# Routed experts on one core: gathers issued ahead of older scatters, and two buffers for the scatter

**Profiler page.** How to read it: one execution, slowest core, us unless ns; L and a number is a source line. 1 busy time by engine, 2 the same in 40 slices (tenths; PEclk the granted TensorE clock), 3 DMA queues, 4 the chain that set the end, 5 groups by cost and what they waited for, 6 DMA issues and landing times.

```text
span 1245.4 us, 22494 instructions
## 1 busy us (share of the span) xinstructions
PE 1157.3 (93%) x6538; PEld 982.6 (79%) x6539; DVE 576.4 (46%) x1453; ACT 374.0 (30%) x940; POOL 392.9 (32%) x533
## 2 busy tenths in 40 slices
PE   8999999999999999994799999999989999999955
PEld 7867777777777777773677888888878888888844
DVE  0356666666666666658633333333233333333312
ACT  2234444444444444432511222212112122212201
POOL 1122222222232222221423344334333334333321
PEclk9899999999999999996899999999999999999978
DMA  9315555555555555556894333333873333333681
GB/s 340 128 57 182 183 177 183 184 178 178 179 180 180 180 182 182 179 183 233 255 333 88 67 67 59 60 67 67 251 216 64 66 67 61 59 65 67 201 253 26
DMA packets 51975, 184.59 MB, mean 148 GB/s; under 512 B 6900, under 2 KB 11508, under 8 KB 44150
## 3 DMA queue, kind: packets, MB, share of 16 engines
q1 hardware_dynamic: 36086, 147.13, 34.3%
q0 software_dynamic: 15872, 37.24, 16.4%
HBM read 102.52 MB, written 81.79 MB: 148 GB/s over the span
## 4 chain that ended last, share of the span: by engine, by line
PE 46%; DMA 26%; POOL 9%; ACT 7%; DVE 6%; issue 3%; SPq 2%; POOLq 0%; DVEq 0%; ACTq 0%
DMA cutting<-in_wpack 18%; PE bank L1098 8%; POOL blk_hl L474 8%; PE bank L1099 8%; PE bank L1102 8%; PE bank L1116 7%; ACT blk_hl L623 3%; PE bank L1120 3%; ACT ex L627 3%; DMA ring<-expert_parts 3%; PE bank L1065 3%; DMA rows_out<-acc,s_idx 3%; PE bank L1262 2%; PE bank L1108 2%; DMA h<-xn_rows,g_idx 2%
## 5 line engine op out<-in xcount | busy, mean ns | idle before, releaser
L1098 PE MATMUL bank<-ring,xnT_hl 128*128 x560 | 212.9, 380 | 15.2 <-DMA ring<-expert_parts 11.8
L1099 PE MATMUL bank<-ring,xnT_hl 128*128 x560 | 204.8, 366 | 0.0
L539 POOL DMA_INDIRECT rows_out<-acc,s_idx x70 | 112.3, 1605 | 212.1 <-DVE acc L1005 212.1
L474 POOL TENSOR_TENSOR blk_hl<-cutting,blk_hl 128x1408 fp32r<-128x1408 f32 x32 | 102.7, 3208 | 217.7 <-DVE mixw L862 211.0
L692 ACT ACTIVATE hT_hl<-bank 128x512 fp32r<-128x512 f32 x70 | 42.0, 600 | 360.9 <-PE bank L1109 360.9
L1102 PE MATMUL bank<-ring,xnT_hl 128*128 x560 | 135.9, 365 | 0.0
L1014 DVE TENSOR_TENSOR hT_hl<-bank,hT_hl 128x512 fp32r<-128x512 f32 x70 | 48.3, 691 | 177.2 <-ACT hT_hl L692 177.2
L1098 PEld LDWEIGHTS bank<-ring,xnT_hl 128*128 128x128 f32 x560 | 106.5, 190 | 27.8 <-issue 19.0
L1116 PE MATMUL bank<-ring,hT_hl 128*128 x420 | 116.3, 413 | 2.7 <-issue 1.9
L1099 PEld LDWEIGHTS bank<-ring,xnT_hl 128*128 128x128 f32 x560 | 106.7, 190 | 8.5
L1005 DVE COPY acc<-bank 128x512 f32<-128x512 f32 x70 | 48.4, 691 | 138.8 <-PE bank L1121 77.6
(11 more groups left out here) (242 smaller groups left out, 2183.5 us busy)
## 6 DMA issues: line engine op xcount, KB each, us to landing
expert_parts<-blk_hl SPq DMA_DIRECT2D x32, 1408.0 KB, 5.8
ring<-expert_parts SPq DMA_DIRECT2D x24, 1408.0 KB, 8.9
cutting<-in_wpack SPq DMA_DIRECT2D x32, 704.0 KB, 7.4
xn_rows<-xn SPq DMA_DIRECT2D x32, 256.0 KB, 4.7
rows_out<-acc SPq DMA_DIRECT2D x32, 256.0 KB, 3.8
ring<-expert_parts SPq DMA_DIRECT2D x8, 704.0 KB, 8.0
ring<-expert_parts SPq DMA_DIRECT2D x16, 224.0 KB, 8.9
fold<-in_WqT SPq DMA_DIRECT2D x3, 1024.0 KB, 9.0
```

The source lines that it names most:

```text
L474: nc.gpsimd.tensor_tensor(blk_hl[:, 1, :], blk_raw, part(blk_hl, 0), ALU.subtract).then_inc(c_lo, 1)
L539: pool.indirect_dma_start(out=out[:, :], out_offset=bass.IndirectOffsetOnAxis(ap=s_idx[:, 0:1], axis=0), in_=y_sb[:], in_offset=None, comp ...
L1098: MM(dst, x[0], w[0], start=start and n == 0, stop=False)
L1099: MM(dst, x[0], w[1], start=False, stop=False)
```

**Timings so far.**

| what | us |
|---|---|
| time, median of 3 runs | 1246.7 (1245.08 to 1247.02) |
| time of the profiled execution | 1247.1 |
| its span | 1245.4 |
| TensorE busy (PE) | 1157.3, 93% of the span |
| GpSimd busy (POOL) | 392.9, 32% |
| VectorE busy (DVE) | 576.4, 46% |
| ScalarE busy (ACT) | 374.0, 30% |

**Task.**

```python
def _L0_ffn_ref(x, gate_w, w1, w2, w3, sw1, sw2, sw3, expert_bias):
    scores = softmax(xf @ gate_w)
    _, sel = top_k(scores + expert_bias[None, :], 2)
    ...
    routed_in = xf[token_idx] * top_scores_sorted[:, None]
    h = silu(ragged_dot(routed_in, w1, counts)) * ragged_dot(routed_in, w3, counts)
    routed_out = ragged_dot(h, w2, counts)
    out = silu(xf @ sw1) * (xf @ sw3) @ sw2
    return out.at[token_idx].add(routed_out)
```

**Modification.** GpSimd issues each gather one scatter earlier: in the turn for tiles 2t and 2t+1 it now issues the scatters of 2t-4 and 2t-3 in place of 2t-3 and 2t-2, so four scatters instead of three are left for after the last gather. The scatter's rows and row numbers get a second buffer each (`y_other` lies where `tail` lay, which is no longer used then). VectorE's copy and GpSimd's copy of the row numbers wait for the scatter of two tiles before; the scatter's DMA alone still waits until the last one has landed.

```diff
+        tail_at = (nc.sbuf_base + 31) // 32 * 32
         tail = sb("tail", [SUMS + 4, DIM], f32r)
+        y_other = nc.alloc_sbuf_tensor_at("y_other", [P, DIM], f32, offset=tail_at)
...
-        s_idx = sb("s_idx", [P, 1], u32)
+        s_idx = [sb(f"s_idx{c}", [P, 1], u32) for c in range(2)]
...
-        xgT_hl, rgate, ract, rhT_hl, y_sb = xnT_hl, gate_t, act, hT_hl, acc
+        xgT_hl, rgate, ract, rhT_hl, y_sb = xnT_hl, gate_t, act, hT_hl, [acc, y_other]
...
-            def scatter(j, first=False):
+            def scatter(t, c, first=False):
+                j = 2 * t + c
                 if not first:
-                    pool.wait_ge(s_scatter, 16 * j)
-                nc.gpsimd.tensor_copy(s_idx[:], slot_idx[:, bass.ds(j, 1)]).then_inc(R["e_sidx"], 1)
+                    pool.wait_ge(s_scatter, 16 * (j - 1))
+                nc.gpsimd.tensor_copy(s_idx[c][:], slot_idx[:, bass.ds(j, 1)]).then_inc(R["e_sidx"], 1)
                 pool.wait_ge(R["e_sidx"], j + 1)
                 pool.wait_ge(R["e_ysb"], j + 1)
+                if not (first and c == 0):
+                    pool.wait_ge(s_scatter, 16 * j)
                 pool.sem_inc(s_issue, 1)
...
+            def slot_pair(t, first=False):
+                gather(t, 0)
+                scores(t - 1, 1)
+                scatter(t - 2, 0, first)
+                gather(t, 1)
+                scores(t, 0)
+                scatter(t - 2, 1, first)
...
-            scatter(0, first=True)
-            with pool.Fori(2, SLOT_TILES // 2) as t:
-                gather(t, 0)
-                scores(t - 1, 1)
-                scatter(2 * t - 3)
-                gather(t, 1)
-                scores(t, 0)
-                scatter(2 * t - 2)
+            slot_pair(2, first=True)
+            with pool.Fori(3, SLOT_TILES // 2) as t:
+                slot_pair(t)
             scores(SLOT_TILES // 2 - 1, 1)
-            for j in range(SLOT_TILES - 3, SLOT_TILES):
-                scatter(j)
+            for t in range(SLOT_TILES // 2 - 2, SLOT_TILES // 2):
+                for c in range(2):
+                    scatter(t, c)
...
-            def y_out(j):
+            def y_out(t, c, first=False):
+                j = 2 * t + c
                 dve.wait_ge(R["e_yps"], j + 2)
-                dve.wait_ge(s_scatter, 16 * j)
-                V.tensor_copy(y_sb[:], bank[4][:]).then_inc(R["e_ysb"], 1)
+                if not first:
+                    dve.wait_ge(s_scatter, 16 * (j - 1))
+                V.tensor_copy(y_sb[c][:], bank[4][:]).then_inc(R["e_ysb"], 1)
```

More of the change, by code:

```diff
@@ L530, in scores @@
                 nc.gpsimd.tensor_copy(score[c][:], slot_score[:, bass.ds(j, 1)]).then_inc(R["e_idx"], 1)
-            def scatter(j, first=False):
+            def scatter(t, c, first=False):
+                j = 2 * t + c
                 if not first:
-                    pool.wait_ge(s_scatter, 16 * j)
-                nc.gpsimd.tensor_copy(s_idx[:], slot_idx[:, bass.ds(j, 1)]).then_inc(R["e_sidx"], 1)
+                    pool.wait_ge(s_scatter, 16 * (j - 1))
+                nc.gpsimd.tensor_copy(s_idx[c][:], slot_idx[:, bass.ds(j, 1)]).then_inc(R["e_sidx"], 1)
                 pool.wait_ge(R["e_sidx"], j + 1)
                 pool.wait_ge(R["e_ysb"], j + 1)
+                if not (first and c == 0):
+                    pool.wait_ge(s_scatter, 16 * j)
                 pool.sem_inc(s_issue, 1)
-                pool.indirect_dma_start(out=out[:, :], out_offset=bass.IndirectOffsetOnAxis(ap=s_idx[:, 0:1], axis=0),
-                                        in_=y_sb[:], in_offset=None, compute_op=ALU.add).then_inc(s_scatter, 16)
+                pool.indirect_dma_start(out=out[:, :],
+                                        out_offset=bass.IndirectOffsetOnAxis(ap=s_idx[c][:, 0:1], axis=0),
+                                        in_=y_sb[c][:], in_offset=None, compute_op=ALU.add).then_inc(s_scatter, 16)
+            def slot_pair(t, first=False):
[5 more added lines that the diff above has]
+                scatter(t - 2, 1, first)
             gather(0, 0, first=True)
@@ L1015, in h_lo, with slot_pair @@
                                 part(rhT_hl, 0), ALU.subtract).then_inc(R["e_hlo"], 1)
+            def slot_pair(t, first=False):
+                h_lo(2 * t - 1)
+                gate(t, 0)
+                x_lo(2 * t + 1)
+                y_out(t - 1, 1, first)
+                h_lo(2 * t)
+                gate(t, 1)
+                x_lo(2 * t + 2)
+                y_out(t, 0)
             x_lo(0)
@@ L1022, in _ @@
             x_lo(2)
[L1023 to L1038, removed]
+            y_out(0, 0, first=True)
+            slot_pair(1, first=True)
+            with dve.Fori(2, SLOT_TILES // 2 - 1) as t:
+                slot_pair(t)
+            t = SLOT_TILES // 2 - 1
+            h_lo(2 * t - 1)
+            gate(t, 0)
+            x_lo(2 * t + 1)
+            y_out(t - 1, 1)
+            h_lo(2 * t)
+            gate(t, 1)
+            y_out(t, 0)
+            h_lo(2 * t + 1)
+            y_out(t, 1)
         @block.tensor
```

**After the run.** Faster: a run takes 1.1% less time than it did.

The changed kernel takes 1231.99 us (median of 5 runs, 1231.5 to 1239.59) against 1246.7 us before: a ratio of 0.989, 95% interval 0.986 to 0.991. The forecast was 1238.2 us, between 1235.5 and 1243.0: the direction was right, and the gain of 14.7 us was larger than the 8.5 us forecast.

What follows compares the result with a forecast made beforehand. TensorE was taken to bound the routed stage, idling only beside weight loads. 7 us from two loaded stretches plus 1.5 us at the end made 8.5 us: 1246.7 - 8.5 = 1238.2 us, between 1235.5 and 1243.0.

Steps and rivals of the forecast that it cites:

- gathers issued earlier: GpSimd's queue: one scatter fewer before each gather, so it goes out about one tile earlier; waits were 1 to 3 us each.
- the last load: Third stretch, late in the routed stage: gives nothing; TensorE waits 11.8 us for weights, which swallows whatever it gains ahead.
- the end: Last copy, in its own buffer, need not wait 4.63 us for the scatter before; 0.69 and 1.33 us overlap: 1.5 us.
- the two loaded stretches: Where expert weight loads fill the DMA engines: TensorE idles 3.8 and 5.0 us; 7 of 8.8 us counted as gain.
- the 8.5 us that the transposes wait for gathered rows: TensorE's transposes from 640 us on: this wait was taken as nearly all the idle time in the first two stretches.
- Taking the copy out of the chain of scatters: Scatters waited for the previous landing and VectorE's copy; the change removes the copy from that chain; no separate size given.
- The pile of scatters at the end: After the last weight load: four scatters instead of three drain, about 6.4 us apart, giving about 1250 us; slower had chance 0.03.

**Why the prediction named the place and missed the size.**

The forecast was that TensorE loses time only beside the loads of weights, that gathers issued earlier would give most of it back, that the last load would give nothing, and that the end gains 1.5 us: 8.5 us in all. Measured were 14.7 us, outside of the range. The place came out; the size of the gain did not, and neither did the belief that the new order by itself would bring it.

**The main cause of the gain, shown.** TensorE starts an undisturbed tile every 8.27 us, so what a group of tiles took beyond that is lost time. Beside the loads of experts 4 and 5 one scatter follows the other every 10.6 us. Before the change that lag reached TensorE, and eight tiles in two loaded stretches (tiles 3 to 6 and 32 to 37) cost it 5.9 + 6.8 = 12.7 us more than undisturbed ones. After it, in a profile of an execution near the median, they cost 0.0 + 1.6 us: with the new order and the second row buffer together the scatters may lag while TensorE goes on. With the loads of experts 4 to 7 left out of both kernels the gain shrank to 4.9 us, and no tile that has no load beside it became faster in any run.

**The step that failed is the size of the loss in the two loaded stretches.** The forecast took TensorE's idle time there (3.8 + 5.0 us) and counted 7 of 8.8 us. The spacing of the tiles shows 12.7 us lost, of which 11.1 came back. The stretches that were summed ended at 662 and 930 us, before the last slow tiles did; but even from the first of these tiles to the last, idle time understates the stall. The kernel before:

```profile
639.49:670.19 30.70, 26.27 (x130) 21.88 (x129) 8.57 (x15) 5.18 (x9) 10.07 (x17) 1.00 0.81 217
885.13:933.25 48.12, 43.09 (x216) 36.47 (x215) 14.47 (x25) 8.62 (x15) 15.34 (x26) 1.00 0.86 258
```

That is 4.43 + 5.03 = 9.46 us idle, at a granted clock of 1.00, where 12.7 us were lost. TensorE's timeline from the transposes of a tile whose rows came late to its up product:

```profile
660.34 0.66 PE L1262 MATMUL bank<-ident,h 128*128 128x128 f32 x4 [1.53 <-DMA h<-xn_rows,g_idx]
661.32 1.66 PE L1116 MATMUL bank<-ring,hT_hl 128*128 x6 [0.32 <-issue]
...
664.82 0.47 PE L1098 MATMUL bank<-ring,xnT_hl 128*128 x1 [0.67 <-issue]
```

And the same of an undisturbed tile:

```profile
686.73 0.60 PE L1262 MATMUL bank<-ident,xn 128*128 128x128 f32 x4
...
689.73 0.37 PE L1098 MATMUL bank<-ring,xnT_hl 128*128 x1
```

After the wait of 1.53 us the late tile still needs 4.48 us from its transposes to its up product, where the other needs 3.00. Of the 1.48 us between them 0.32 + 0.67 show as idle, and the 0.67 lay behind the end of the stretch that was summed (662 us). The Trainium skill (Perfetto Trace Analysis, section Identifying the Most-Contended Engine) says that matmul busy time is not a good measure of how close TensorE is to its roofline, because pipelined instructions look smaller in the trace. The page does not speak of stalls; in this trace busy time misleads there too, with 9.46 us idle against 12.7 us lost.

The waits were also laid to the wrong place. The forecast read nearly all of the 8.8 us of idle time as the 8.5 us that the transposes wait for gathered rows. TensorE's waits for rows from 640 to 940 us, kernel before (us in total, times, longest):

```profile
PE bank L1262 <- DMA h<-xn_rows,g_idx: 5.3, 3, 2.4
...
PE bank L1262 <- DMA xn<-xn_rows,g_idx: 1.0, 1, 1.0
```

Only 6.3 of the 8.5 us lie in the two stretches; the other 2.2 us stood beside the last load. The other idle time there, 3.2 us from the first of the slow tiles to the last, is short gaps for which the trace names no releaser, nearly all right behind late rows, as the two above.

**The order was thought to do it, with the buffers as a help: that was wrong as well.** With the new order alone the kernel took 1245.4 us (ratio 0.999, interval 0.997 to 1.002), with the buffers alone 1245.2 us (1.001, interval 0.999 to 1.004), with both 1232. The lag of the scatters reaches TensorE in two ways: through the gather that stands behind a scatter in GpSimd's queue, and through VectorE's copy, which cannot empty the PSUM bank before the only row buffer is free. With the order alone the waits for gathers vanished and TensorE waited 4.9 us for the copy; with the buffers alone it went on waiting for gathers, 7.7 us. The intervals do not exclude a gain of some 4 us by the order alone, or of 2 us by the buffers alone. The second buffer for the row numbers does not matter: without it the kernel took 1232.3 us.

**Taking the copy out of the chain of scatters did not speed the chain.** Before, each turn, from one scatter to the next, held the landing, the copy and two releases, and took 10.6 us; with the buffers alone each scatter was released by the landing itself, and a turn took 10.7 us. Why the landing then takes longer was not isolated; it fits a pace set by the DMA engines that the load of weights fills. The Trainium skill (DMA: Bandwidth & Descriptors, section Issuing engines are not separate DMA queues) says that DMAs started by the scalar, sync or gpsimd engine run on the same 16 DMA engines in the end and interleave. The trace fits that: a scatter, started by GpSimd, lands in 4.8 us in the median of the whole run before, and in 8.5 us between 885 and 925 us, where SyncE's loads of weights run and the 16 DMA engines are 94% busy. So the change gives no faster scatters, but room for them to lag: by an estimate from the turns before the change, 4 turns of 10.6 us against 4 tiles of 8.27 are 9.4 us of lag per load, a little over the tile of room that order and buffer give together. Two profiles of the changed kernel fit this sum, which is no proof of it. In the one, four turns took 46.9 us, 13.9 us of lag; a gather came 4.6 us late, the tiles there lost 7.5 us and the execution took 1239.6 us. In the other, four turns took 43.5 us, 10.4 us of lag; the tiles lost 1.6 us and the execution took 1232.9 us.

**The last load gave next to nothing, as forecast.** TensorE's wait for the weights grew from 11.8 us to 14.8 and 14.5 us in two profiles of the changed kernel, while the 2.2 us that it had waited for rows there went away; the three tiles there (66 to 69) took 0.5 and 1.3 us less.

**The end was counted at 1.5 us and gave about 0.7.** The chain that ended last, kernel before (start, us, what):

```profile
1230.18 4.82 DMA rows_out<-acc,s_idx
...
1235.09 0.70 DVE acc L1005
...
1235.82 0.75 issue
1236.57 1.56 POOL rows_out L539
```

And changed, in the execution of 1232.9 us:

```profile
1216.58 4.87 DMA rows_out<-acc,s_idx
...
1221.59 0.75 issue
1222.33 1.56 POOL rows_out L544
```

From the landing to the start of the last scatter it took 1.57 us before and 0.88 after. The copy of 0.70 us is gone; the 0.75 us between GpSimd's release and the start of its DMA follow whatever releases it, and had been counted with the copy as time that is saved. The pile of scatters at the end that the forecast named as the way to a slower kernel did not come: from the last transposes to the end it is 27.0 us, against 27.7.

So between the profile before and that of the execution of 1232.9 us, 11.1 us came back in the two stretches (7 counted), 1.3 beside the last load (nothing counted) and 0.7 at the end (1.5 counted). Another 1.2 us lie ahead of tile 3. These are not shown to be the change's: the start of the routed stage lay anywhere between 610.3 and 618.6 us in the eight profiles.

**What to carry to other kernels.**

Where a slow chain of transfers holds back the bottleneck engine, find every way by which it does so (the queue that its next input stands in, and the buffer that its output goes to) and free them all: one of two was worth nothing that could be measured here, both together 1.1%. Ask how much lag builds up while the disturbance lasts, and compare it with the room that the change gives. Measure a stall by the spacing of an instruction that comes once per tile, against undisturbed tiles, and not by the engine's idle time.

**What was not expected of the hardware.**

The turn of the scatters under the load was nearly the same with and without a copy and its releases in it (10.6 and 10.7 us), though leaving them out of the chain of the last scatters, where no load is, saved 0.70 us. And TensorE's clock fell in some of these stretches, at a cost that no wait shows. In the changed kernel a single wait of 4.59 us was followed by a lower clock: the mean granted clock between 855 and 930 us was 0.95 of 2.4 GHz, between 916 and 921 us it was 0.50, the lower level of 1.2 GHz, and the tile after the wait took 10.99 us in place of 8.27 with no idle time in it. In the kernel before, waits of up to 2.38 us left the clock at 1.00 in the same stretch. With the buffers alone, waits of 2.06 and 2.32 us there were each followed by some 3 to 4 us at the lower level, and the mean between 885 and 925 us was 0.91. So the length of a wait alone does not tell in these traces whether the clock falls.
